# Pipelines written out in three stages of a graph network, a new order of copies in its sums, and a table copy moved to the second edge layer

### Which function is being tuned?

```
h = jnp.maximum(_layernorm(x), 0.0)
x = x + _L0_gnn_ref(h, src, dst, ...)          # attention over edges, Wo, batch norm, W1/ReLU/W2, batch norm
h = jnp.maximum(_layernorm(x), 0.0)
x = x + _L1_gnn_ref(h, ..., src, dst, node_type_8, edge_type_16)
    # hW[t] = h @ W_edge[t] + b_edge[t] for 16 edge types; message hW[etype, src], averaged by type and summed at dst
    # hN[t] = h @ W_node[t] + b_node[t] for 8 node types; out = relu(hN[ntype] + sum)
h = jnp.maximum(_layernorm(x), 0.0)
x = x + _L2_gnn_ref(h, edge_index, edge_weight, W0, W1)
h = jnp.maximum(_layernorm(x), 0.0)
x = x + _L3_gnn_ref(h, edge_attr_64, edge_attr_4, edge_index, ...)   # MLP keys and values per edge, softmax at dst, sums
```

### What was edited?

- project_qkv, mix_0 and mix_1: the hardware loops become straight-line code for the 49 pairs, in which every engine works on another pair at the same step; buffers exist two to four times, with a semaphore for each. ReLU moves from VectorE to ScalarE's copies; the copy of the queries moves to ScalarE. The stores move from ScalarE's queue to SyncE's. In mix_0 the batch-norm statistics are taken piece by piece inside the pass that makes the values, and the degrees, type indicators and counts are made for all windows at once inside the second pass; the node products wait for the picking of four types of the window before, not of all.
- edges_1: the rows of destinations are loaded by ScalarE's queue; SyncE's queue copies the attribute table there as 68 rows of 0.83 MB, one each 6 groups of 440. The first stage no longer copies it.
- edges_3_sums: ScalarE makes the one-hot and the copy of the exponentials of the next group first, and then the distances of the one behind it.

```diff
...
@@ -352,28 +352,44 @@
...
+                def load(j):
+                    after(sp, h_ready, j, 4)
+                    sp.dma_start(xt[:, j % 4], pair(x, j)).then_inc(x_in[j % 4], 16)
...
+                for s in range(HT + 3):
+                    if s + 3 < HT:
+                        load(s + 3)
+                    j = s - 2
+                    if 0 <= j < HT:
+                        after(sp, hT_ready, j)
+                        sp.dma_start(flat_pair(dram.hT, j), hT[:, j % 3]).then_inc(hT_out[j % 3], 16)
+                    j = s - 3
+                    if 0 <= j < HT:
+                        after(sp, kv_ready, j)
+                        sp.dma_start(pair(dram.kv, j), kv[:, j % 3]).then_inc(kv_out[j % 3], 16)
...
+                for s in range(HT + 1):
+                    j = s - 1
+                    if j >= 0:
+                        after(dve, std_ready, j)
+                        after(dve, h_ready, j, 2)
+                        nc.vector.reciprocal(rstd[:, j % 2, :], std[:, j % 2, :]).then_inc(rstd_ready, 1)
+                    if s < HT:
+                        arrived(dve, x_in, s)
+                        after(dve, var_ready, s, 2)
+                        for u in range(2):
+                            t = nc.vector.bn_stats(stats[:, s % 2, u, :], xt[:, s % 4, u, :])
+                        t.then_inc(stats_ready, 1)
+                    if j >= 0:
+                        after(dve, rstd_ready, j)
+                        after(dve, turned, j, 2)
+                        for u in range(2):
+                            t = nc.vector.tensor_scalar(h[:, j % 2, u, :], xt[:, j % 4, u, :], mv[:, j % 2, u, 0:1],
+                                                        rstd[:, j % 2, u:u + 1], ALU.subtract, ALU.mult)
+                        t.then_inc(h_ready, 1)
+                    if s < HT:
+                        after(dve, stats_ready, s)
+
+                        after(dve, std_ready, s, 2)
+                        after(dve, h_ready, s, 2)
+                        for u in range(2):
...
+                        after(act, turned, j)
+                        after(act, projected, j, 3)
+                        landed(act, hT_out, j)
+                        nc.scalar.activation(hT[:, j % 3], ps_t[:, j % 2, 0:2 * P].rearrange("p (u e) -> p u e", u=2),
+                                             ACT.Relu).then_inc(hT_ready, 1)
+                    if s < HT:
+                        after(act, var_ready, s)
+                        after(act, rstd_ready, s, 2)
+                        nc.scalar.activation(std[:, s % 2, :], mv[:, s % 2, :, 1], ACT.Sqrt, bias=keep.eps[:]
+                                             ).then_inc(std_ready, 1)
+                    j = s - 2
+                    if j >= 0:
+                        after(act, projected, j)
+                        landed(act, kv_out, j)
+                        nc.scalar.copy(q[:, j * 2 * D:(j + 1) * 2 * D].rearrange("p (w d) -> p w d", w=2),
+                                       ps_o[:, j % 2, :, 0:D])
+                        nc.scalar.copy(kv[:, j % 3], ps_o[:, j % 2, :, D:3 * D]).then_inc(kv_ready, 1)
 
...
@@ -700,306 +737,410 @@
...
+                for s in range(HT + 1):
+                    if s < HT:
+                        after(pe, at_ready, s)
+                        after(pe, aT_ready, s, 2)
+                        for u in range(2):
+                            t = pe.transpose(ps[:, s % 2, u * P:(u + 1) * P], at[:, s % 2, u, :], keep.ident[:])
+                        t.then_inc(at_turned, 1)
+                    j = s - 1
+                    if j >= 0:
+                        after(pe, aT_ready, j)
+                        after(pe, y_ready, j, 2)
+                        pe.matmul(ps[:, 2 + j % 2, 0:2 * P], wo[:], aT[:, j % 2].rearrange("p u e -> p (u e)"), start=True,
+                                  stop=True).then_inc(mixed, 1)
...
+                def node_products(j, u):
+                    w = 2 * j + u
+                    after(pe, hT2_ready, j)
+                    for c in range(VC):
+                        if w:
+                            pe.wait_ge(picked, VT * (w - 1) + 4 * (c + 1))
+                        pe.matmul(ps[:, 4 + c, :], h2T[:, j % 2, u, :], wt[:, (HC + c) * 512:(HC + c + 1) * 512],
+                                  start=True, stop=True).then_inc(typed, 1)
+
+                def edge_product(j, u, c):
+                    after(pe, hw_ready, HC * (2 * j + u) + c, HC)
+                    pe.matmul(ps[:, c, :], h2T[:, j % 2, u, :], wt[:, c * 512:(c + 1) * 512], start=True,
+                              stop=True).then_inc(made, 1)
...
+                for j in range(HT):
+                    node_products(j, 0)
...
-                pe.wait_ge(hT2_ready, HT)
-                products(HT - 1, 0)
-                products(HT - 1, 1)
+                        edge_product(j, 0, c)
+                    if j + 1 < HT:
+                        turn_h(j + 1)
+                    node_products(j, 1)
+                    edge_product(j, 1, 0)
+                    if j + 2 < HT:
+                        turn_z(j + 2)
...
+                for s in range(HT + 3):
+                    if s < HT:
+                        after(dve, at_turned, s, 2)
+                        nc.vector.tensor_tensor(at[:, s % 2].rearrange("p w (h e) -> p w h e", e=DH0),
+                                                windows(s).rearrange("p w (h e) -> p w h e", e=DH0),
+                                                rec[:, 2 * s:2 * s + 2, :].unsqueeze(3).broadcast_to([P, 2, NH0, DH0]),
+                                                ALU.mult).then_inc(at_ready, 1)
+                    j = s - 2
+                    if 0 <= j < HT:
+                        after(dve, mixed, j)
+                        arrived(dve, hT_in, j)
+                        nc.vector.scalar_tensor_tensor(out=windows(j), in0=tokens(ps[:, 2 + j % 2, 0:2 * P]), scalar=cols[:, 0:1],
+                                                       in1=hT[:, j % 4], op0=ALU.add, op1=ALU.add).then_inc(y_ready, 1)
+                    chunks_after(s - 3, y_ready, 1)
+                coefficients(cols[:, 3:4], cols[:, 4:5], 1)
+                for s in range(HT + 4):
+                    if s < HT:
+                        after(dve, y2_ready, s, 4)
+                        nc.vector.tensor_scalar(xc[:, s % 4], windows(s), scale[:, 0:1], shift[:, 0:1], ALU.mult,
+                                                ALU.add).then_inc(xc_ready, 1)
+                    j = s - 3
+                    if 0 <= j < HT:
+                        after(dve, down, j)
+                        nc.vector.scalar_tensor_tensor(out=windows(j), in0=tokens(ps[:, 6 + j % 2, 0:2 * P]), scalar=cols[:, 5:6],
+                                                       in1=xc[:, j % 4], op0=ALU.add, op1=ALU.add).then_inc(y2_ready, 1)
+                    chunks_after(s - 4, y2_ready, 2)
...
+                for j in range(HT):
+                    copy_bias(j)
+                    pick_types(j, 0)
+                    if j + 1 < HT:
+                        normalize(j + 1)
+                    if j + 2 < HT:
+                        scale_z(j + 2)
+                    pick_types(j, 1)
+                    if j + 2 < HT:
+                        add_x(j + 2)
+                        statistics(j + 2)
...
+def edges_1(nc, keep, dram, nodes, attr):
...
-                    due(sp, spread_ready, i, b, -KB)
-                    sp.dma_start(dlr[:, b % KB, :], local_rows(dram, UT * i + b)).then_inc(dlr_in[b % KB], 16)
-                turns(sp, TG, group)
+                flag = sp.alloc_register("attr_unordered")
+                sp.load([flag], keep.unordered[:])
+                with sp.If_eq(flag, 0):
+                    for a in range(KA):
+                        sp.wait_ge(summed, a * (TG // (KA + 2)) + 1)
+                        sp.dma_start(dram.attr[a].rearrange("(p t) -> p t", p=2 * P),
+                                     attr[a].rearrange("(p t) -> p t", p=2 * P)).then_inc(dram.attr_copied, 16)
...
+                    if has(TG, i, b, KB):
+                        due(act, spread_ready, i, b)
+                        load_rows(*step(i, b, KB))
...
+                for b in range(KB):
+                    load_rows(0, b)
...
@@ -1167,58 +1319,96 @@
...
+                for s in range(HT + 1):
+                    j = s - 1
+                    if s < HT:
+                        arrived(dve, x_in, s)
+                        landed(dve, x_out, s)
+                        after(dve, xh_ready, s, 3)
+                        w = nodes[:, s * 2 * AC0:(s + 1) * 2 * AC0].rearrange("p (w c) -> p w c", w=2)
+                        nc.vector.scalar_tensor_tensor(out=x2[:, s % 3], in0=w[:, :, 0:D], scalar=0.0, in1=xt[:, s % 4],
+                                                       op0=ALU.max, op1=ALU.add).then_inc(x2_ready, 1)
+                    if j >= 0:
...
```

(211 more changed lines are left out.)

467 lines of the change are left out of this document (228 added, 239 removed).

### Where does the old version spend its time?

One profiled execution on the slowest core, in us unless ns is written; L12 is line 12 of the kernel. 1 busy time (PEld: TensorE's weight loads), 2 busy tenths in 40 slices (PEclk: granted clock), 3 DMA queues, 4 the chain that ended last, 5 costly groups with the idle time before them and its releaser, 6 DMA issues. The chain is left out here.

```text
span 16070.0 us, 270453 instructions
## 1 busy us (share of the span) xinstructions
PE 10128.9 (63%) x50536; PEld 8292.2 (52%) x50537; DVE 9671.9 (60%) x33658; ACT 4430.3 (28%) x11280; POOL 9242.2 (58%) x8713
## 2 busy tenths in 40 slices
PE   0356666557877777524444444469999999914666
PEld 0155555423356666524444444447777777713555
DVE  2267677525555555555555555458777877785557
ACT  0211111112300000011111111136666666613443
POOL 2077777500057777638888888727777777711113
PEclk9588898758965555556666666689999999958998
DMA  7144444302333333235555555546555556525664
GB/s 251 56 124 128 128 129 128 96 8 113 141 93 78 78 78 78 73 72 70 70 69 70 69 69 70 89 135 146 145 146 145 145 145 146 145 68 143 150 150 114
DMA packets 2082787, 1747.73 MB, mean 109 GB/s; under 512 B 654151, under 2 KB 1808424, under 8 KB 2068394
## 3 DMA queue, kind: packets, MB, share of 16 engines
q0 software_dynamic: 485696, 722.14, 23.0%
q1 hardware_dynamic: 1535562, 927.79, 20.9%
q10 hardware_dynamic: 61408, 96.48, 1.8%
HBM read 1281.70 MB, written 525.27 MB: 112 GB/s over the span
## 5 line engine op out<-in xcount | busy, mean ns | idle before, releaser
L1275 POOL DMA_INDIRECT scratch_side<-e_sums,e_index x1760 | 2779.5, 1579 | 549.1 <-issue 482.7
L1038 POOL DMA_INDIRECT e_msg<-scratch_hw,e_gidx x1760 | 1687.2, 959 | 1985.8 <-ACT e_gidx L1076 1449.7
L543 POOL DMA_INDIRECT e_kv<-scratch_kv,e_gidx x1760 | 1729.8, 983 | 1000.8 <-issue 513.6
L1290 PE MATMUL e_ps_j<-e_same,e_collect 128*128 128x128 f32 x3520 | 900.0, 436 | 1948.4 <-DVE e_same L1341 1948.4
L1770 POOL DMA_INDIRECT e_skv<-scratch_skv,e_gidx x1760 | 1752.8, 996 | 649.9 <-issue 542.3
L1290 PEld LDWEIGHTS e_ps_j<-e_same,e_collect 128*128 128x128 f32 x3520 | 771.0, 323 | 2068.4 <-DVE e_same L1341 1829.9
L1807 PE MATMUL e_ps_h<-l_kvq,e_spread 128*128 x3520 | 1507.8, 509 | 110.4 <-issue 60.8
L1066 PE MATMUL e_ps_a<-e_msg,e_collect 128*128 128x128 f32 x3520 | 904.7, 439 | 653.4 <-issue 407.6
L577 PE MATMUL e_ps_a<-e_vals,e_collect 128*128 128x152 f32 x3520 | 672.2, 342 | 883.4 <-DVE e_vals L664 880.3
L1066 PEld LDWEIGHTS e_ps_a<-e_msg,e_collect 128*128 128x128 f32 x3520 | 783.8, 328 | 692.2 <-issue 430.7
L577 PEld LDWEIGHTS e_ps_a<-e_vals,e_collect 128*128 128x128 f32 x3520 | 558.8, 219 | 996.0 <-issue 559.6
(11 more groups left out here) (335 smaller groups left out, 23408.5 us busy)
## 6 DMA issues: line engine op xcount, KB each, us to landing
e_dlr<-scratch_dlrow SPq DMA_DIRECT2D x880, 128.0 KB, 2.9
e_srow<-scratch_srcrow SPq DMA_DIRECT2D x440, 256.0 KB, 3.4
scratch_v<-e_vo SPq DMA_DIRECT2D x440, 256.0 KB
s_vin<-scratch_v SPq DMA_DIRECT2D x440, 256.0 KB, 2.8
scratch_hw<-m_hw SPq DMA_DIRECT2D x98, 1024.0 KB
e_attr<-scratch_attr SPq DMA_DIRECT2D x1760, 34.0 KB
scratch_attr<-in_attr ACTq DMA_DIRECT2D x1, 56576.0 KB, 193.3
e_dlr<-scratch_dlrow SPq DMA_DIRECT2D x220, 256.0 KB, 3.3
```

The lines of the kernel that those rows point to most:

```text
L543: pool.indirect_dma_start(out=kv[:, b % KB, u, :], out_offset=None, in_=dram.kv, in_offset=bass.IndirectOffsetOnAxis(ap=gidx[:, b // KB, b ...
L1038: pool.indirect_dma_start(out=msg[:, b % KB, u, :], out_offset=None, in_=dram.hw, in_offset=bass.IndirectOffsetOnAxis(ap=gidx[:, b // KB, ...
L1275: pool.indirect_dma_start(out=dram.side[u], out_offset=bass.IndirectOffsetOnAxis(ap=index[:, b % KB, u:u + 1], axis=0), in_=sums[:, b % KB ...
L1290: t = pe.matmul(ps_j[:, b % 2, u, :], collect[:, b % 2, u, :], same[:, b % 2, u, :], start=True, stop=True)
```

### What were the times without the change?

| | |
|---|---|
| time, median of 3 | 16052.72 us (16050.25 to 16055.8) |
| the profiled execution | 16071.83 us, span 16070.0 us |
| busy over the span | TensorE 63%, VectorE 60%, ScalarE 28%, GpSimd 58% |
| moved by DMA | 1747.73 MB, 109 GB/s mean |
| mean granted TensorE clock | 0.771 of full |

### What was expected?

The prediction took no engine as the limit: a pair's steps follow one another, with one buffer for each. Its terms, 130+270+150+135+85+150+160+280-20, sum to 1340 us off, giving 14720 us, between 14480 and 15020.

### Faster or slower?

The kernel now needs 10.0% less time.

The changed kernel takes 14453.17 us (median of 4 runs, 14452.47 to 14455.97), the kernel before 16053.88 us: the ratio is 0.9003 (95% interval 0.8988 to 0.9019), 1600.7 us less. That lies 27 us under the predicted range.

What follows compares the result with a forecast made beforehand.

Steps and rivals of the forecast that it cites:

- what bounds the stages: Where the change acts: no engine is the limit; the steps of a pair follow one another, with one buffer for each.
- the floor of the product pass: Product pass of mix_0: TensorE busy 658 of 840 us, so at most 180 us go; 150 us taken off.
- the other passes of mix_0: First and MLP pass of mix_0: about 2.2 us each per pair, 150 and 135 us off; statistics 85 us off.
- the projection: Projection: from 9.4 us a pair to about 4 us when pipelined, slowed at its start by clearing tables; 270 us off.
- the sums: Sums stage: 440 groups go from 2.85 us to about 2.2, where DMA and VectorE stop them; 280 us off.
- the three terms behind the 370: In mix_0: first pass 150 us off, MLP pass 135 us off, statistics between the passes 85 us off.
- The statistics: Statistics between the passes of mix_0: 85 us off.
- the sums' reason: Sums: TensorE idles mostly for ScalarE, whose copy of a group's exponentials stands behind the next group's one-hot; 280 us off.
- the moved copy: Attribute copy: 130 us off at the start, where the plan's load waits; its rows may cost the second edge layer 20.
- mix_1: Stage mix_1: about 18 pairs in 100 us; ReLU and scaling move from VectorE to ScalarE; 160 us off.

### Why the time came out below the predicted range

The main cause of the measured 1600 us is that the three stages between the edge layers (the projection, mix_0 with its first pass, MLP pass and product pass, and mix_1) became pipelines, in which the engines work on different pairs of windows at one time. The three pipelines alone, without the moved copy and the new order in the sums, took the kernel from 16104 to 14963 us, 1142 us less. The largest part of that is the skew, the order by which each engine is at another pair than the next engine: with the new buffers and division of work, but each engine finishing one pair before the next in the projection, the first two passes of mix_0 and mix_1, the kernel took 478 us more. Straight-line code is a small part: the old loops written out, with nothing else changed, saved 166 us, about 63 of them the 49 loads of ScalarE's table (1.283 us each) in the projection's loop. Beyond that the product pass gave 203 us (798 to 595), mix_1 about 150, and the projection and the first pass some 135 without the skew (401 to 318 us and 250 to 198); which of the buffers, the order and the division of work gave these was not taken apart. The rest of the 1600 us is the moved copy, 149 us, and the sums, 324.

**Right: what bounds the stages.** I had said that no engine was the limit there. The MLP pass shows it plainly: 203 us of TensorE work in 340, at half of its clock, and TensorE waits there for VectorE and ScalarE in turn:

```profile
L805 PE MATMUL m_ps_b<-m_hid,m_w 128*128 128x256 f32 x196 | 101.7, 674 | 45.6 <-ACT m_hid L859 45.6
L799 PE MATMUL m_ps_w<-m_xc,m_w 128*128 128x256 f32 x196 | 101.7, 674 | 95.3 <-DVE m_xc L940 95.3
```

In the changed kernel the same 392 matmul records take 91 us, the granted clock is 0.93, and the pass takes 109 us.

**Wrong: the floor of the product pass.** I took TensorE's busy time, 658 us of 840, as what must remain, so that at most 180 us could go, and put 150 into the sum. The pass lost 242 us and now takes 595, with TensorE busy 582, on the same number of matmuls (1666). This was 92 us of the 267 by which the prediction of 14720 us was too high, and alone more than the 27 by which its range was missed. Busy time is no floor where the engine stops often. TensorE's timeline in the kernel before, one window and the start of the next pair (start and length in us, the instructions merged; in brackets the idle time before):

```profile
4004.42 1.98 PE L825 MATMUL m_ps_w<-m_wt,m_hT 128*128 128x512 f32 x4 [1.83 <-DVEq L987]
4006.33 0.48 PE L827 MATMUL m_ps_b<-m_bt,m_indT 24*128 24x128 f32 x2
4006.74 3.70 PE L831 MATMUL m_ps_w<-m_wt,m_hT 128*128 128x512 f32 x8
4011.34 0.33 PE L817 MATMUL m_ps_t<-keep_ident,m_h 128*128 128x128 f32 x1 [0.89 <-DVEq L974]
```

and in the changed kernel:

```profile
3006.87 0.71 PE L891 MATMUL m_ps<-m_bt,m_indT 24*128 24x128 f32 x4
3007.51 1.98 PE L900 MATMUL m_ps<-m_wt,m_h2T 128*128 128x512 f32 x4
3009.33 3.60 PE L905 MATMUL m_ps<-m_wt,m_h2T 128*128 128x512 f32 x8
3012.76 0.27 PE L880 MATMUL m_ps<-keep_ident,m_h 128*128 128x128 f32 x1
```

Eight records run for 3.60 us, but the next instruction starts 3.43 us after the first of them (3012.76 - 3009.33): the end of one matmul overlaps the start of the next, and a record costs 0.43 us of the engine while it lasts 0.59 in the profile. After each run before a stop that tail counts as busy and hides nothing. Three things make up the 76 us from 658 to 582:

- The clock, about 22 us. With only its loops written out, the pass keeps its order and its stops (147, and 145 in the kernel before), and was busy 636 us at clock 0.98, beside 658 at 0.95.
- The stops, about 34 us. There are 145 (idle time of over 0.03 us ahead of a record), three a pair, where the changed kernel has 5. Each leaves a tail of 0.16 us, 23 us in all; the first record behind a stop takes 0.53 and not 0.43 us to the start of the next where it is a wide one, and 0.05 us more where it is a small one, some 10 us in all.
- The order, about 19 us. The bias products came two at a time (the x2 above) and now come four at a time (the x4), so TensorE turns from wide products to bias products and back 49 times and not 98. Counted from start to start, each turn costs 0.39 us.

The lines of the kernel before would have told most of it: 24 wide records a pair at the mean spacing inside a run, (3.70 - 0.59) / 7 = 0.444 us, make an estimate of 10.7 us, or 522 us for 49 pairs, and the small transposes and bias products come on top (some 60 us, as the 582 show).

The Trainium skill, "Perfetto Trace Analysis", section "Identifying the Most-Contended Engine", warns that the busy share of matmuls is a poor measure of how close a kernel is to its limit, because they are pipelined. This trace agrees that it is a poor one, with 658 us busy before and 582 after for the same records. The Trainium skill, "TensorE: Matmul & The Clock Gate", section "Wait — 56ns, not 53.3ns?", gives 215.7 ns from start to start for 512 columns at full clock; the 0.43 us of a record here is twice that.

In what way the changed pass ended the stops was not taken apart, except for one part: the finer wait of node products on four picked types gives nothing; with the wait on all eight back the pass took 596 us.

**Wrong in size: the other passes of mix_0, the projection, the sums.** I put the projection at about 4 us a pair, 270 us less; it lost 311. While the tables are cleared it runs slower (about 10 pairs in the first 78 us), and after that it takes about 2.2 us a pair, at full clock. For the first two passes of mix_0 and their statistics I took 370 us and they lost 420: I had put about 2.2 us a pair, and they take 1.7 (84 us for 49) and 2.2 (109), the statistics now inside. Two of the three terms behind the 370 were misread, in opposite directions. I took the MLP pass at 5.1 us a pair, 250 us for 49 pairs; but those 250 us hold 310 of the pass's 392 matmul records, so 39 pairs, and a pair took 6.4 us, by which its 135 us would have been about 208. The statistics got 85 us, while TensorE's gaps behind the two passes are 27 and 24 us, 51 at most. The sums lost 324 and not 280, at 2.11 us a group where I had estimated 2.2, with DMA and VectorE as what stops them there; what holds the pace is not shown (VectorE is busy 725 of 943 us, DMA 0.82).

**Right: the sums' reason.** TensorE waited for a copy of exponentials that stood behind the next group's one-hot on ScalarE. With only that copy moved ahead, and the distances in their old place, the sums took 929 us, as with both moves (927).

**Right: the moved copy.** It was to save 130 us at the start and cost the second edge layer about 20. Put back at the start, it cost 149 us, and the first stage waited 112 us again for one small row of its plan, and not 9. The second edge layer took 2212 us with the 68 rows of the copied table and 2225 without them, so they cost it nothing that can be seen. GpSimd sets the pace there: of the 2100 us from 3450 on, its gathers keep it busy for 1591, and for another 478 it waits for nothing but its own issue.

**Right in size, wrong in part of the reason: mix_1.** 160 us were expected and 150 went, but not by the skew: with every engine finishing a pair before the next it still took 144 us. So the buffers, the stores that nobody waits for or the work given to ScalarE make this gain, and that its size came out is in part luck.

### What carries over to other kernels?

Before estimating what a pipeline can win, take the floor of an engine from the spacing of its instructions inside an undisturbed run, not from its busy time, which holds the tail of every run before a stop and whatever clock the stops left it. Where several engines pass one item along with a buffer each, skewing the engines' streams won far more here than straight-line code (478 us against 166); but try the order of each stage by itself, as one stage needed no skew at all. A large transfer that nobody needs early can go into a later stage that is bound by an engine's issue.

### What was not expected of the hardware?

- The MLP pass has the same 392 matmul records in the kernel before, in the one with its loops written out, in the one without the skew and in the changed one. With stops it is busy 203 us, at a granted clock of 0.50 (1.2 GHz), in 340, 321 or 326 us; with the stream skewed 91 us, at a mean granted clock of 0.93 (near 2.4 GHz). The Trainium skill, "TensorE: Matmul & The Clock Gate", section "What's actually happening", says that the slow clock is the default and activity lifts it; the four runs agree, and deeper buffers alone (326 us) did not lift it.
- The sums run at 2.11 us a group in both orders of ScalarE's work, though ScalarE waits 307 us for the rows in one and 1 us in the other. DMA is busy 0.82 to 0.83 in both, at about 200 GB/s. What holds that pace is not settled.
- The second edge layer was no slower with 57 MB copied beside its gathers (DMA share 0.36 and 104 GB/s, against 0.30 and 78). From the first gather to the end of the last it took 2213 to 2219 us in the four kernels that copy there and 2221 to 2226 in the four that do not. Why it is some us shorter with the copy is open.
